# A graph convolution: all edge groups ordered by source block, in two regions, instead of part ordered and part accumulated

### Which function is being tuned?

```python
h = x @ W_in
Wij = ssp(f_ij[:, 0, :] @ W_f1 + b_f1) @ W_f2 + b_f2      # ssp(x) = softplus(x) - log(2)
x_ij = h[idx_j] * Wij * f_ij_cutoff                       # idx_j = dst, one row per edge
agg = jax.ops.segment_sum(x_ij, idx_i, num_segments=n_atoms)   # idx_i = src
out = ssp(agg @ W_o1 + b_o1) @ W_o2 + b_o2
result = _layernorm(x + out, axis=-1)
```

### What does the change do?

All 416 groups are written to ordered places, in two regions of 246 and 170 groups, each with its own counts, places and chunks (346 and 270, 616 together). The first region's chunks are read and summed, two per group, while the second region's groups are written; the second region's chunks run in steps of their own after the last group has landed. The three accumulators, their zero fill, the merge and the adding DMAs are gone. `ps_w` and `ps_h` have two PSUM buffers instead of one. The output stage loads two block sums per batch, and VectorE adds them.

```diff
-SORTED = 288
+REGION_ENDS = (246, GROUPS)
+REGION_GROUPS = [e - s for s, e in zip((0,) + REGION_ENDS, REGION_ENDS)]
+REGION_CHUNKS = [g + OUT_BLOCKS for g in REGION_GROUPS]
+CHUNKS = sum(REGION_CHUNKS)
-CHUNKS_PER_GROUP = 3
+CHUNKS_PER_GROUP = 2
...
-        ps_z, ps_w, ps_h, ps_m, ps_c = ps[:, 0:2, :], ps[:, 2, :], ps[:, 3, :], ps[:, 4:6, :], ps[:, 6:8, :]
+        ps_z, ps_w, ps_h, ps_c = ps[:, 0:2, :], ps[:, 2:4, :], ps[:, 4:6, :], ps[:, 6:8, :]
...
+        CHUNK_STEPS = FIRST + 1 + -(-CHUNKS // CHUNKS_PER_GROUP)
...
+        def over_edges(engine, step, lead, lag, with_chunks):
+            done = -lead
+            for r in range(REGIONS + 1):
+                if r < REGIONS:
+                    begin = REGION_ENDS[r - 1] if r else 0
+                    first, last = -(-(begin + lag + RING) // UNROLL), (REGION_ENDS[r] - lead) // UNROLL
+                else:
+                    if not loop_chunks[0]:
+                        break
+                    first, last = -(-(GROUPS + lag + RING) // UNROLL), CHUNK_STEPS // UNROLL
...
-                if isinstance(i, int) and k == 0:
+                if isinstance(i, int) and k in CHUNK_FROM:
+                    for n in range(RING):
+                        sp.wait_ge(landed[n], ring_uses_in_all(n, REGION_ENDS[CHUNK_FROM.index(k)]))
...
-            clear_first(range(CLEAR_BEFORE, CHAINS * (rows_each // ZERO_ROWS)))
...
-                    nc.gpsimd.indirect_dma_start(
-                        out=accum[k],
...
-                        in_=merged[:, c % MERGED_SLOTS, q, :], in_offset=None,
-                        compute_op=ALU.add).then_inc(added[k], 16)
...
-                if needed(group(i, c)):
-                    pe.wait_ge(msg_done, group(i, c))
-                nc.tensor.matmul(ps_w, ones16[:, 0:P], bias3[:, 0, :], start=True, stop=False)
+                if needed(group(i, c) - 1):
+                    pe.wait_ge(msg_done, group(i, c) - 1)
+                nc.tensor.matmul(ps_w[:, c % 2, :], ones16[:, 0:P], bias3[:, 0, :], start=True, stop=False)
...
                     filter_in(i, c + 1)
                     add_chunk(i, c, 0)
                     filter_out(i, c)
-                    merge(i, c - 1)
                     add_chunk(i, c, 1)
                     pick_rows(i, c + 1, windows)
-                    add_chunk(i, c, 2)
...
             def edge_step(i, c):
-                sum_step(i, c - 1, 2)
                 hot_step(i, c, 0)
                 rank_step(i, c + 1, 0)
                 pick_step(i, c + 2)
+                sum_step(i, c - 1, 1)
                 rank_step(i, c + 1, 1)
-                same_step(i, c)
-                hot_step(i, c, 1)
-                sum_step(i, c, 0)
                 msg_step(i, c)
+                hot_step(i, c, 1)
                 rank_step(i, c + 1, 2)
-                idx_step(i, c - 1)
-                hot_step(i, c, 2)
-                sum_step(i, c, 1)
+                sum_step(i, c, 0)
                 ssp_step(i, c + 1)
                 rank_step(i, c + 1, 3)
                 slot_step(i, c + 1)
...
-                for j in range(4):
-                    row = sp.value_load(last_row[0:1, ds(b * 4 + j, 1)], min_val=0, max_val=(CHUNKS - 1) * P)
-                    sp.dma_start(acc_in[j * 32:(j + 1) * 32, c % NODE_SLOTS, CHAINS, :],
...
-                for q in range(CHAINS):
+                for q in range(REGIONS):
                     sp.dma_start(acc_in[:, c % NODE_SLOTS, q, :],
-                                 accum[q][ds(b * BATCH, BATCH), :].rearrange("(p k) f -> p (k f)", k=4)).then_inc(
-                        acc_loaded[c % NODE_SLOTS], 16)
+                                 block_sums[ds(b * BATCH + SUM_FROM[q], BATCH), :].rearrange(
+                                     "(p k) f -> p (k f)", k=4)).then_inc(acc_loaded[c % NODE_SLOTS], 16)
```

More of the change, by code:

```diff
@@ L46 @@
 NODE_SLOTS = 4
-CLEAR_BEFORE = 6
-ZERO_ROWS = 10
 PARTS = 3
-MERGED_SLOTS = 3
+RING = 3
 EPS = 1e-5
-SORTED = 288
-SORTED_TILES = SORTED * TILES_PER_GROUP
-SORTED_EDGES = SORTED * GROUP
+REGION_ENDS = (246, GROUPS)
+REGIONS = len(REGION_ENDS)
+FIRST = REGION_ENDS[0]
 HIGH, LOW = 13, 8
 BLOCKS = HIGH * LOW
-REAL_BLOCKS = -(-ATOMS // P)
-CHUNKS = SORTED + REAL_BLOCKS
-CHUNKS_PER_GROUP = 3
+OUT_BLOCKS = ROWS // P
+REGION_GROUPS = [e - s for s, e in zip((0,) + REGION_ENDS, REGION_ENDS)]
+REGION_CHUNKS = [g + OUT_BLOCKS for g in REGION_GROUPS]
+CHUNKS = sum(REGION_CHUNKS)
+CHUNK_FROM = [sum(REGION_CHUNKS[:r]) for r in range(REGIONS)]
+SLOT_FROM = [(sum(REGION_GROUPS[:r]) + r) * GROUP for r in range(REGIONS)]
+SUM_FROM = [(sum(REGION_CHUNKS[:r]) + r * (BLOCKS + 1)) * P for r in range(REGIONS)]
+SUM_ROWS = (CHUNKS + REGIONS * (BLOCKS + 1)) * P
+COUNTED = [-(-g * TILES_PER_GROUP // P) for g in REGION_GROUPS]
+CHUNKS_PER_GROUP = 2
 SLOT_ROW = 132
@@ L64, with gnn_program @@
 assert 0 <= TILES - REAL_TILES < TILES_PER_GROUP
[L65 to L71, removed]
+assert BLOCKS * P > SPARE + P and CHUNKS_PER_GROUP * UNROLL % CHUNK_BUFS == 0
+assert UNROLL % (2 * SECTION_SLOTS) == 0 and UNROLL % RING == 0
+assert all(e % 2 == 0 for e in REGION_ENDS)
+def gnn_program(nc, x_rows, x_cols, dst_row, src_col, dst_col, cut_col, src_turned, rbf_t,
+                w_in, w_f1, b_f1, w_f2, b_f2, w_o1, b_o1, w_o2, b_o2, lane, eye, before, ramp, diag, chunk_rows, out):
     f32, bf16, i16, i32, u32 = (mybir.dt.float32, mybir.dt.bfloat16, mybir.dt.int16,
@@ L92, in gnn_program @@
         span_dram = nc.dram_tensor("span_dram", [1, SECTIONS], f32).ap()
[L93 to L96, removed]
+        counts_dram = nc.dram_tensor("counts_dram", [REGIONS, HIGH, P, LOW], f32).ap()
+        slots = nc.dram_tensor("slots", [(GROUPS + REGIONS) * GROUP, SLOT_ROW], f32).ap()
+        block_sums = nc.dram_tensor("block_sums", [SUM_ROWS, FEAT], f32).ap()
         w_in_sb = sb("w_in_sb", [P, FEAT], f32)
@@ new lines, in gnn_program @@
+        counts = sb("counts", [P, REGIONS, BLOCKS], f32)
+        next_slot = sb("next_slot", [P, REGIONS, BLOCKS], f32)
+        totals = sb("totals", [BLOCKS, REGIONS, P], f32)
+        block_i = sb("block_i", [BLOCKS, 2, REGIONS], i32)
+        block_f = sb("block_f", [BLOCKS, 3, REGIONS], f32)
+        MOST = max(COUNTED)
+        marks = MOST * P * (HIGH + LOW) // 2
+        low_bits = h_arena[:, 0:sum(COUNTED) * P].bitcast(i32)
+        high_bits = y_arena[:, 0:sum(COUNTED) * P].bitcast(i32)
@@ L145, in gnn_program @@
+        high16 = sb("high16", [P, sum(COUNTED) * P], bf16)
+        low16 = sb("low16", [P, sum(COUNTED) * P], bf16)
+        in_high = arena[:, 0:MOST * P * HIGH // 2].bitcast(bf16).rearrange("p (n a i) -> p n a i", a=HIGH, i=LOW)
+        in_low = arena[:, MOST * P * HIGH // 2:MOST * P * (HIGH + LOW) // 2].bitcast(bf16).rearrange(
             "p (n b j) -> p n b j", b=LOW, j=LOW)
-        picked = arena[0:BLOCKS, 0:P * LOW].rearrange("p (n j) -> p n j", j=LOW)
-        picked_sum = arena[0:BLOCKS, P * LOW:P * LOW + P]
@@ L170, in gnn_program @@
         gath_idx = sb("gath_idx", [P, 2, TILES_PER_GROUP], i32)
-        gap = sb("gap", [P, MERGED_SLOTS, TILES_PER_GROUP], f32)
-        az, ez, yz, act1, same = (arena[:, k * 2 * GROUP:(k + 1) * 2 * GROUP].rearrange("p (s e) -> p s e", s=2)
-                                  for k in range(5))
+        az, ez, yz, act1, agg_t = (arena[:, k * 2 * GROUP:(k + 1) * 2 * GROUP].rearrange("p (s e) -> p s e", s=2)
+                                   for k in range(5))
         h_cut = arena[:, 10 * GROUP:12 * GROUP].rearrange("p (s q f) -> p s q f", s=2, q=TILES_PER_GROUP)
@@ L295, in scatters_in_all, with region, ring_uses_in_all @@
-        def scatters_in_all(k):
-            return len(range(SORTED_TILES + k, REAL_TILES, CHAINS))
+        loop_region, loop_chunks = [0], [False]
+        CHUNK_STEPS = FIRST + 1 + -(-CHUNKS // CHUNKS_PER_GROUP)
+        def region(i, c):
+            return sum(group(i, c) >= e for e in REGION_ENDS[:-1]) if isinstance(i, int) else loop_region[0]
+        def ring_uses(i, c):
+            return (i * (UNROLL // RING) + c // RING + 1) * 16 * TILES_PER_GROUP
+        def ring_uses_in_all(slot, groups):
+            return 16 * TILES_PER_GROUP * len(range(slot, groups, RING))
@@ L339, in pipeline @@
                 step(last, c)
-        def over_edges(engine, step, lead, lag):
-            a_first, a_last = 1, (SORTED - lead) // UNROLL
-            b_first, b_last = -(-(SORTED + lag + MERGED_SLOTS) // UNROLL), (GROUPS - lead) // UNROLL
-            for c in range(-lead, UNROLL * a_first):
-                step(0, c)
-            loop_sorted[0] = True
-            with engine.Fori(a_first, a_last) as i:
-                for c in range(UNROLL):
-                    step(i, c)
-            loop_sorted[0] = False
-            for c in range(UNROLL * a_last, UNROLL * b_first):
-                step(0, c)
-            with engine.Fori(b_first, b_last) as i:
-                for c in range(UNROLL):
-                    step(i, c)
```

(201 more changed lines are left out.)

426 lines of the change are left out of this document (135 added, 291 removed).

### What did one profiled run look like?

The page is one execution under the profiler, slowest core; times in us unless marked ns, Lnnn a source line. Parts: engine busy times, 40 slices in busy tenths (PEclk is TensorE's granted clock), DMA queues, the critical chain, the costliest instruction groups (busy, mean ns, idle before and its releaser), DMA issues. The chain is left out here.

```text
span 2876.1 us, 67953 instructions
## 1 busy us (share of the span) xinstructions
PE 2020.1 (70%) x14207; PEld 1547.9 (54%) x14438; DVE 1988.2 (69%) x6665; ACT 1518.2 (53%) x3629; POOL 2060.4 (72%) x1768
## 2 busy tenths in 40 slices
PE   4567766676656666667665788888888888888454
PEld 4444444444444444444443677777777777777233
DVE  5577777777777777777777676667666666667455
ACT  2466666666666666666666444444444444443365
POOL 3277777777777777777777678878887787778332
PEclk8698899888998998998899899999999999999676
DMA  9833333333333333333333699899999999999565
GB/s 301 326 98 95 97 97 96 96 96 96 96 95 96 96 95 96 96 95 96 96 96 100 158 203 202 193 202 197 202 199 192 203 192 199 193 200 188 177 203 171
DMA packets 333492, 433.24 MB, mean 151 GB/s; under 512 B 53914, under 2 KB 196034, under 8 KB 333142
## 3 DMA queue, kind: packets, MB, share of 16 engines
q1 hardware_dynamic: 216166, 295.01, 36.8%
q0 software_dynamic: 115328, 132.33, 21.3%
q10 hardware_dynamic: 1856, 4.61, 0.5%
HBM read 258.15 MB, written 173.58 MB: 150 GB/s over the span
## 5 line engine op out<-in xcount | busy, mean ns | idle before, releaser
L586 POOL DMA_INDIRECT slots<-arena,row_idx x1152 | 1133.0, 984 | 352.8 <-issue 311.3
L609 POOL DMA_INDIRECT accum<-arena,row_idx x509 | 830.0, 1631 | 223.4 <-issue 143.0
L743 PE MATMUL ps<-h_win,y_arena 128*128 128x128 bf16 x4992 | 388.5, 234 | 331.7 <-ACT arena L932 328.8
L781 PE MATMUL ps<-arena 128*128 128x128 f32 x3088 | 447.2, 289 | 152.7 <-DVE arena L1207 150.9
L781 PEld LDWEIGHTS ps<-arena 128*128 128x128 f32 x3088 | 386.4, 197 | 278.0 <-DVE arena L1207 248.3
L743 PEld LDWEIGHTS ps<-h_win,y_arena 128*128 128x128 bf16 x4992 | 332.6, 105 | 377.6 <-DVE y_arena L1134 297.9
L755 PE MATMUL ps<-w_f_sb,arena 128*128 128x128 f32 x3328 | 466.4, 286 | 82.6 <-DVE arena L1157 68.7
L720 PE MATMUL ps<-rbf_in,w_f_sb 128*128 128x512 f32 x832 | 512.0, 701 | 9.2 <-DMA rbf_in<-rbf_t 9.2
L932 ACT ACTIVATE arena<-ps,cut_sb 128x128 f32<-128x128 f32 x1664 | 475.6, 369 | 66.1 <-PE ps L743 66.1
L755 PEld LDWEIGHTS ps<-w_f_sb,arena 128*128 128x128 f32 x3328 | 475.0, 205 | 43.0 <-issue 26.2
L1186 DVE SCALAR_TENSOR_TENSOR rank_all<-ramp_sb,hi_f,next_slot 128x104 f32<-128x104 f32 x1152 | 368.7, 320 | 30.9 <-DVE row_idx L1198 24.8
(11 more groups left out here) (130 smaller groups left out, 1767.1 us busy)
## 6 DMA issues: line engine op xcount, KB each, us to landing
arena<-slots SPq DMA_DIRECT2D x386, 264.0 KB
head_arena<-dst SPq DMA_DIRECT2D x208, 256.0 KB
block_sums<-h_arena SPq DMA_DIRECT2D x386, 64.0 KB
h_win<-h_parts SPq DMA_DIRECT2D x208, 96.0 KB
accum<-zero_rows POOLq DMA_DIRECT2D x30, 640.0 KB, 6.7
arena<-accum SPq DMA_DIRECT2D x75, 256.0 KB, 3.0
slots<-arena,row_idx POOLq DMA_INDIRECT x1152
rbf_in<-rbf_t SPq DMA_DIRECT2D x208, 84.0 KB
```

Source lines behind the costliest of these rows:

```text
L586: nc.gpsimd.indirect_dma_start(out=slots, out_offset=bass.IndirectOffsetOnAxis(ap=row_idx[:, c % MERGED_SLOTS, q:q + 1].bitcast(u32), axis=0),
L609: nc.gpsimd.indirect_dma_start(out=accum[k], out_offset=bass.IndirectOffsetOnAxis(ap=row_idx[:, c % MERGED_SLOTS, q:q + 1].bitcast(u32), a ...
L743: last = nc.tensor.matmul(ps_h[:, q * FEAT:(q + 1) * FEAT], lhs, rhs, start=(t == 0), stop=(t == PARTS - 1))
L781: last = nc.tensor.matmul(ps_c[:, turn(c, r, 2), 0:FEAT], one_hot[:, turn(c, r, ONE_HOTS), t, :], chunk[:, turn(c, r, CHUNK_BUFS), t, 0:FEAT],
```

### What were the times without the change?

| what | value |
|---|---|
| median of 3 runs | 2869.19 us (2867.76 to 2877.76) |
| profiled execution: its own time, and its span | 2878.01 us, 2876.1 us |
| GpSimd (POOL) busy | 2060.4 us, 72% |
| TensorE (PE) busy | 2020.1 us, 70% |
| VectorE (DVE) busy | 1988.2 us, 69% |
| ScalarE (ACT) busy | 1518.2 us, 53% |
| HBM read, written | 258.15 MB, 173.58 MB |

### Faster or slower?

Change in run time: +15.7%.

The changed kernel took 3321.39 us, median of 4 runs (3320.68 to 3324.03), against 2869.42 us (4 runs of before). The ratio is 1.157, with a 95% interval of 1.1547 to 1.1593: slower by 452 us, on the side that was forecast, but beyond the stated range (2950 to 3220 us).

The account below looks back on a forecast made before the run. GpSimd was to bound the first region, VectorE-TensorE handoffs the second, and DMA bytes the exposed last chunks: 293 + 1267 + 1156 + 405 = 3121 us, stated as 3110 us, range 2950 to 3220 us.

Parts of the forecast that it names:

- The ordered stage stays paced by GpSimd, at 5.15 us per group: First 246 groups: GpSimd's indirect writes set the pace, second PSUM buffers gain nothing; 246 x 5.15 = 1267 us.
- The second region costs 6.8 us per group, by VectorE and TensorE handing work to each other: Next 170 groups: VectorE 6.0 us busy, TensorE 5.7 us, plus handoffs inside a step; 6.8 us each, 1156 us.
- Head and output stage become 50 us shorter: Start and end of kernel: zero fill and half the partial sums' loads go, more groups counted; about 343 to 293 us.
- The last chunks cost 1.5 us each, 405 us, by the bytes that they move: After the last group: 270 chunks alone, 328 KB each at 199 GB/s, above TensorE's 1.16 and VectorE's 1.09 us; nothing hides them.
- The byte price: Last chunks: 328 KB each at 199 GB/s, for a 92% DMA share, about 1.5 us per chunk.
- Slower, because the exposed chunks cost more than the slower groups save: Whole kernel: dropping the 8.2 us groups saves less than the exposed last chunks cost; slower by over 0.5%, chance 0.89.
- the two regions: Edge groups: 1267 us for the first 246 and 1156 us for the next 170, 2423 us forecast.
- head and end: Start of kernel and output stage: about 343 us before, 50 us less after, about 293 us.
- its own sum: Whole span: 293 + 1267 + 1156 + 405 = 3121 us, against the stated forecast of 3110 us.

### Why was the prediction right in sign and wrong in size?

**The main cause.** The forecast was 3110 us, slower, with a range of 2950 to 3220 us; the changed kernel took 3321 us. The last 270 chunks can only start when every group has landed, so nothing hides them, and SyncE paces them at 2.56 us each. They take 697 us of the profiled execution; with them left out the kernel took 2629.6 us, 692 us less and 237 us less than the kernel before. The gains (172 us in the edge groups, 69 us in the output stage, 12 us in the head) are real and too small.

**The ordered stage stays paced by GpSimd, at 5.15 us per group.** Right: 5.13 us in the first region, so the second PSUM buffers brought nothing there that shows.

**The second region costs 6.8 us per group, by VectorE and TensorE handing work to each other.** A little high: 6.47 us. The mechanism fits the waits (79 us of VectorE for TensorE and 144 us of TensorE for VectorE in 600 us, and GpSimd waits for VectorE), but no run took it apart. VectorE was busy for 5.5 us per group, where 6.0 us had been added up.

**Head and output stage become 50 us shorter.** They became 82 us shorter: 12 us before the first write, and 69 us in the output stage. The zero fill and half of the partial sums' loads are gone; no run shows how much each of these gave.

**The last chunks cost 1.5 us each, 405 us, by the bytes that they move.** This is the step that failed; it mis-sized the term by 292 us. I took the DMA rate of a stretch in which the DMA engines were 92% busy (199 GB/s), and compared it with TensorE and VectorE only. The engine that issues the transfers was left out of the comparison. A chunk needs two issues of SyncE, and each took about 1.25 us: a register load of 0.27 us, a register step of 0.15 us, the issue proper of 0.35 us, and gaps. Two of them are 2.5 us, during which the DMA engines were only 50% busy. The byte price itself was too high: with the stores issued by ScalarE the DMA engines moved 254 GB/s at a share of 0.89, and a chunk took 1.32 us.

Three runs show that this is what paced the chunks. With the row of the store taken from the loop counter instead of a table, so that a register load and the steps about it go (and the sums land in rows that the output stage does not read), the time fell by 177 us and a chunk took 1.92 us. With the stores issued by ScalarE it fell by 315 us, to 3006.8 us, and a chunk took 1.32 us; the DMA share rose to 0.89. With loads issued six chunks ahead instead of four it fell by only 6 us, so the distance ahead was not the limit. Even at 1.32 us SyncE stays the pacer: its loads and the issue time have 85% of the chain of waits there.

The Trainium skill, in "Perfetto Trace Analysis", section "DMA Optimizations", says that balancing DMAs across the engines that can issue them may help where descriptor generation is the bottleneck, with an issuing engine that looks busy with slices. The 315 us of the moved stores agree with that remedy; the sign was another here, since the issues proper filled only 0.71 of 2.56 us, and register loads, register steps and gaps most of the rest. The Trainium skill says in "DMA: Bandwidth & Descriptors", section "Issuing engines are not separate DMA queues", that only the issuing time is saved that way and that this is usually small beside the transfer. Here it was not: two issues took 2.5 us, and the transfers kept the DMA engines busy for 0.50 of 2.56 us, 1.28 us.

**Slower, because the exposed chunks cost more than the slower groups save.** Right. With the stores moved to ScalarE the chunks still take 360 us, against 230 us of gains that are left there in the profiled executions (the edge groups end 26 us later than in the changed kernel), and the kernel ends at 1.0487 of the time before (1.047 to 1.0505). So 315 of the 452 us went with the stores' issues. That a kernel without any limit from SyncE would still be slower is an estimate that no run shows: at TensorE's 1.16 us per chunk (338.3 us for 291 chunks in the kernel before), 270 chunks would take 313 us, more than the 254 us of all gains.

The terms account for the miss: 292 us too little for the chunks, 58 us too much for the two regions (2423 forecast, 2365 measured), 36 us too much for head and end (293 forecast, 257 measured) give 198 us, and the sum had been 3121 us against a span of 3319 us. The forecast of 3110 us lies 11 us under its own sum, without a reason given.

### What carries over to other kernels?

When work is moved out from behind something that hid it, price it again by every engine that touches it, the issuing engine too: count its register loads and DMA issues per piece, because here it stood in no table of busy times and showed only in the chain of waits. Late loads beside half idle DMA engines, as here at a share of 0.50, are a reason to look at the issuer; moving one direction of the traffic to an engine that was idle in that stretch gave back 315 us. And splitting a sort into regions leaves the last region's read-back exposed, as here 270 chunks, however the others are hidden.

### What did the runs show of the hardware that was not expected?

- A SyncE load or store with its row from a table cost about 1.25 us of SyncE's time, though its issue proper is 0.35 us. With the row of the store taken from the loop counter, and no other change, a chunk cost 0.66 us less.
- TensorE's granted clock fell where the loads came late, from 1.00 in the second region (the level of 2.4 GHz) to a mean of 0.62 in the last chunks: some chunks' eight matmuls took 2.07 us, others 1.16, so both levels (1.2 and 2.4 GHz) occurred. It was a follower and not the cause: even 2.07 us is less than the 2.56 us of a chunk, and with SyncE relieved the clock was 0.91 (one register load less per chunk) and 1.00 (stores on ScalarE).
